# Four more pair units on POOL and VectorE, with symmetric pair sums and a new order of work

**Profile.** The page is one execution under the profiler, slowest core; times in us unless marked ns, Lnnn a source line. Parts: engine busy times, 40 slices in busy tenths (PEclk is TensorE's granted clock), DMA queues, the critical chain, the costliest instruction groups (busy, mean ns, idle before and its releaser), DMA issues.

```text
span 56.0 us, 1017 instructions
## 1 busy us (share of the span) xinstructions
PE 50.3 (90%) x336; PEld 28.7 (51%) x336; DVE 44.0 (79%) x79; ACT 34.6 (62%) x73; POOL 39.4 (70%) x30
## 2 busy tenths in 40 slices
PE   4999559999999999999999999999999999899500
PEld 2338359888873835616623233236643743599400
DVE  0020798999899879999998997999997886999800
ACT  0190713949841969769989975999977994140000
POOL 1000092775999999999999999999999999600000
PEclk9999999999999999999999999999999999999999
DMA  0568999600000000000000000000000310000592
GB/s 0 146 117 293 328 387 375 233 10 0 0 0 0 6 0 12 0 0 0 0 0 0 6 0 0 0 12 0 0 0 0 124 63 0 0 0 0 186 313 63
DMA packets 3684, 3.74 MB, mean 67 GB/s; under 512 B 352, under 2 KB 2912, under 8 KB 3680
## 3 DMA queue, kind: packets, MB, share of 16 engines
q1 hardware_dynamic: 3104, 3.23, 17.5%
q10 hardware_dynamic: 576, 0.46, 2.7%
HBM read 2.64 MB, written 1.05 MB: 66 GB/s over the span
## 4 chain that ended last, share of the span: by engine, by line
POOL 43%; PE 19%; DVE 12%; DMA 8%; POOLq 6%; issue 4%; SPq 1%; DVEq 0%
POOL pairs L281 36%; PE z_ps L691 13%; DMA x_sb<-xT_in 8%; POOLq L58 6%; POOL low L273 5%; DVE pair_sum L528 4%; PE lin_ps L731 3%; DVE y L576 2%; PE z_ps L756 2%; POOL uT L261 2%; DVE y L584 2%; DVE sum_ps L455 1%; POOL x2T L268 1%; DVE x L569 1%; PE z_ps L686 1%
## 5 line engine op out<-in xcount | busy, mean ns | idle before, releaser
L281 POOL TENSOR_TENSOR pairs<-aT 128x1024 f32<-128x1024 f32 x16 | 30.1, 1910 | 1.0 <-ACT aT L345 1.0
L357 ACT ACTIVATE h<-z_ps 128x512 f32<-128x512 f32 x41 | 21.7, 611 | 4.7 <-PE z_ps L763 2.5
L528 DVE TENSOR_REDUCE pair_sum<-pairs 128x32 f32<-128x1024 f32 x16 | 18.9, 1211 | 0.9 <-POOL pairs L281 0.9
L778 PE MATMUL sum_ps<-h,gather_sb 128*32 128x512 f32 x96 | 12.4, 602 | 0.0
L255 POOL TENSOR_TENSOR xq<-x_sb,qe 128x256 f32<-128x256 f32 (+1 forms) x5 | 3.9, 791 | 7.9 <-ACT qe L327 7.9
L691 PE MATMUL z_ps<-zT,wl_sb 128*128 128x256 f32 x24 | 5.7, 382 | 1.2 <-DVE zT L482 1.2
L759 PEld LDWEIGHTS z_ps<-high,pick_r 32*128 32x128 f32 x44 | 2.4, 181 | 7.8 <-ACT h L357 5.7
L678 PE MATMUL z_ps<-const-bfloat16-1.0 128*128 128x512 bf16 (+1 forms) x20 | 5.3, 440 | 0.8 <-PEq L927 0.8
L759 PE MATMUL z_ps<-high,pick_r 32*128 32x512 f32 x44 | 5.9, 495 | 0.0
L731 PE MATMUL lin_ps<-wl_sb,uT 128*128 128x256 f32 x24 | 5.9, 388 | 0.0
L691 PEld LDWEIGHTS z_ps<-zT,wl_sb 128*128 128x128 f32 x24 | 4.4, 190 | 2.0 <-issue 1.5
(11 more groups left out here) (57 smaller groups left out, 56.0 us busy)
## 6 DMA issues: line engine op xcount, KB each, us to landing
outT<-y SPq DMA_DIRECT2D x3, 256.0 KB, 2.3
wl_sb<-w_lin_in SPq DMA_DIRECT2D x2, 256.0 KB, 5.5
x_sb<-xT_in SPq DMA_DIRECT2D x2, 256.0 KB, 5.9
x_sb<-xT_in ACTq DMA_DIRECT2D x2, 128.0 KB, 5.3
x_sb<-xT_in SPq DMA_DIRECT2D x2, 128.0 KB, 5.1
pick_sb<-pick_in SPq DMA_DIRECT2D x1, 256.0 KB, 5.8
outT<-y SPq DMA_DIRECT2D x2, 128.0 KB, 2.4
wl_sb<-w_lin_in SPq DMA_DIRECT2D x1, 128.0 KB, 4.8
```

What stands on the lines that cost most here:

```text
L281: nc.gpsimd.tensor_tensor(pairs[:, n % SLOTS, :, :], rows.unsqueeze(2).to_broadcast([P, N, N]), rows.unsqueeze(1).to_broadcast([P, N, N]), ...
L357: nc.scalar.activation(h[:, k % RING * STRIPS + s, :], z_at(k, s)[:, :], ACT.Relu).then_inc(s_h_act, 1)
L528: nc.vector.tensor_reduce(pair_sum[:, n * N:(n + 1) * N], pairs[:, n % SLOTS, :, :], mybir.AxisListType.X, ALU.add, apply_absolute_value=T ...
L778: mm = nc.tensor.matmul(sum_ps[s * N:(s + 1) * N, :], gather_sb[:, c, :], h[:, k % RING * STRIPS + s, :], start=(c == 0), stop=(c == CHUNK ...
```

**Starting point.**

| | before |
|---|---|
| median of three runs | 57.71 us (57.61 to 57.77) |
| time of the profiled execution | 58.04 us |
| its span, first to last instruction | 56.0 us |
| TensorE (PE) busy | 50.3 us, 336 matmuls |
| VectorE (DVE) busy | 44.0 us, 79 instructions |
| POOL busy | 39.4 us, 30 instructions |
| ScalarE (ACT) busy | 34.6 us, 73 instructions |
| granted TensorE clock, mean | 1.000 |

**Reference program.**

```python
def layer0(v, q, W3, b3, W2, b2):
    q_emb = relu(q @ W3 + b3)
    x = (n * v + sum(v, axis=1, keepdims=True)) * q_emb[:, None, :]
    return relu(x @ W2 + b2)

def layer1(v, q, W1, b1, W2, b2, W3, b3):
    qe = relu(q @ W3 + b3)
    pairs = (v[:, :, None, :] + v[:, None, :, :]) * qe[:, None, None, :]
    h = relu(einsum('nijd,de->nije', pairs, W1) + b1)
    return relu(sum(h, axis=2) @ W2 + b2)

x = x + layer0(x, cond, ...)
x = x + layer1(x, cond, ...)
```

**Modification.** The second feature half of the last tile of the last group (four batches, one feature half: four units) leaves the TensorE way and is formed and added up like group 0. So group 3 has 384 columns instead of 512 on the TensorE way. Units are taken in twos (a twin). POOL forms of each unit a block of all 32 rows by the upper 16 columns and a block of the lower 16 rows by the lower 16 columns, 768 sums; VectorE reads the first block a second time, the other way round, so that it still adds 1,024 values per unit. Four of the seven strips that VectorE cut go to ScalarE. The orders of all engines are changed. The diff, cut to its core:

```diff
-SLOTS = 8
+SLOTS = 5
 UNITS = KD * GB
+HALF = N // 2
+BLOCKS = N + HALF
+TWINS = UNITS // 2
+
+MORE_AT = LAST
+MORE = STRIPS
+MORE_TWINS = MORE // 2
...
-ON_VECTOR = [(), (), (1,), (), (3,), (3,), (1, 2), (0,), (), (), (1,), ()]
+ON_VECTOR = [(), (), (), (), (2,), (), (1,), (), (), (), (1,), ()]
...
                 at = slice(k * GR, (k + 1) * GR)
-                pool.wait_ge(s_pair_sum, (k + 1) * GB)
+                pool.wait_ge(s_pair_sum, (k + 1) * TWINS)
...
             def low_part(g):
                 pool.wait_ge(s_high[g], 1)
-                nc.gpsimd.tensor_tensor(low[:, g, :], a2[:, g, :], high[:, g, :],
+                n = width(g)
+                nc.gpsimd.tensor_tensor(low[:, g, 0:n], a2[:, g, 0:n], high[:, g, 0:n],
                                         ALU.subtract).then_inc(s_low[g], 1)
 
-            def pair(n):
-                rows = aT[:, n * N:(n + 1) * N]
-                pool.wait_ge(s_aT, n // GB + 1)
+            def more_linear():
+                pool.wait_ge(s_more_sum, 1)
+                pool.wait_ge(s_a_more, 2)
+                nc.gpsimd.tensor_tensor(more_mix[:, :].rearrange("p (m i) -> p m i", i=N),
+                                        a_more[:, :].rearrange("p (m i) -> p m i", i=N),
+                                        more_sum[:, :].unsqueeze(2).to_broadcast([P, MORE, N]),
+                                        ALU.add).then_inc(s_more_mix, 1)
+
+            def more_total():
+                pool.wait_ge(s_pair_sum, 2 * (TWINS + MORE_TWINS))
+                pool.wait_ge(s_more_mix, 1)
+                nc.gpsimd.tensor_tensor(x2T_more, pair_sum[:, W:], more_mix[:, :], ALU.add).then_inc(s_x2_more, 1)
+
+            def pair_block(n, at, rows, cols):
+
+                both = aT[:, 2 * n * N:2 * (n + 1) * N].rearrange("p (u i) -> p u i", u=2)
+                shape = [P, 2, rows.stop - rows.start, HALF]
+                return nc.gpsimd.tensor_tensor(pairs[:, n % SLOTS, :, at, :],
+                                               both[:, :, rows].unsqueeze(3).to_broadcast(shape),
+                                               both[:, :, cols].unsqueeze(2).to_broadcast(shape), ALU.add)
+
+            def pair_upper(n):
+                if n < TWINS:
+                    pool.wait_ge(s_aT, 2 * n // GB + 1)
+                else:
+                    pool.wait_ge(s_a_more, 1)
                 if n >= SLOTS:
-                    pool.wait_ge(s_pair_sum, n - SLOTS + 1)
-                nc.gpsimd.tensor_tensor(pairs[:, n % SLOTS, :, :],
-                                        rows.unsqueeze(2).to_broadcast([P, N, N]),
-                                        rows.unsqueeze(1).to_broadcast([P, N, N]),
-                                        ALU.add).then_inc(s_pair, 1)
+                    pool.wait_ge(s_pair_sum, 2 * (n - SLOTS + 1))
+                pair_block(n, slice(0, N), slice(0, N), slice(HALF, N)).then_inc(s_pair, 1)
+
+            def pair_lower(n):
+                if n < TWINS:
+                    pool.wait_ge(s_aT, 2 * n // GB + 1)
+                else:
+                    pool.wait_ge(s_a_more, 1)
+                if n >= SLOTS:
+                    pool.wait_ge(s_pair_sum, 2 * (n - SLOTS + 1))
+                pair_block(n, slice(N, BLOCKS), slice(0, HALF), slice(0, HALF)).then_inc(s_pair, 1)
...
             gated(0, 1)
             gated(1, 0)
             gated(1, 1)
+            gated(2)
             gated(3)
-            gated(2)
-            pair(0)
-            pair(1)
+            pair_upper(0)
+            pair_lower(0)
+            pair_upper(1)
             low_part(1)
-            pair(2)
-            pair(3)
+            pair_lower(1)
+            pair_upper(2)
+            pair_lower(2)
             gated1(3)
-            pair(4)
-            pair(5)
+            pair_upper(3)
+            pair_lower(3)
             low_part(2)
-            pair(6)
+            pair_upper(4)
+            pair_lower(4)
+            pair_upper(5)
+            pair_lower(5)
             low_part(3)
-            pair(7)
-            pair(8)
-            pair(9)
-            pair(10)
-            pair(11)
-            pair(12)
+            pair_upper(6)
+            pair_lower(6)
+            pair_upper(7)
+            pair_lower(7)
+            pair_upper(8)
+            pair_lower(8)
             own_sum(0)
-            pair(13)
-            pair(14)
-            pair(15)
+            pair_upper(9)
+            more_linear()
+            pair_lower(9)
+            more_total()
...
+            def more_rows():
+                act.wait_ge(s_a2[MORE_AT], 1)
+                nc.scalar.activation(aT[:, W:], more_ps, ACT.Identity, bias=quarter_b1[:, 1:2],
+                                     scale=0.25).then_inc(s_a_more, 1)
+
+            def more_scaled():
+
+                act.wait_ge(s_a2[MORE_AT], 1)
+                nc.scalar.activation(a_more[:, :], more_ps, ACT.Identity, bias=eight_b1[:, :],
+                                     scale=8.0).then_inc(s_a_more, 1)
...
             first()
+            gates(0)
             shifted(0, 0)
-            gates(0)
             shifted(0, 1)
             gates(1)
+            shifted(2, 0)
+            shifted(3, 0)
             shifted(1, 0)
+            shifted(1, 1)
+            pick_parts()
+            own_rows(0)
             shifted1(0, 0)
-            shifted(1, 1)
-            shifted(3, 0)
-            shifted(2, 0)
-            own_rows(0)
             shifted1(1, 0)
-            pick_parts()
+            own_rows(1)
+            high_part(1)
+            shifted(3, 1)
             shifted(2, 1)
-            own_rows(1)
-            shifted(3, 1)
-            high_part(1)
+            shifted1(1, 1)
             cut(0, 0)
...
+            shifted1(2, 0)
+            shifted1(2, 1)
             cut(1, 0)
+            shifted1(3, 0)
             cut(1, 1)
+            shifted1(0, 1)
             cut(1, 2)
-            shifted1(3, 0)
             cut(1, 3)
-            shifted1(2, 0)
             cut(2, 0)
+            cut(2, 1)
             cut(2, 2)
             cut(2, 3)
             high_part(2)
             cut(3, 0)
-            shifted1(2, 1)
+            shifted1(3, 1)
             cut(3, 1)
             cut(3, 2)
             cut(3, 3)
+            more_rows()
...
             cut(4, 1)
-            cut(4, 2)
+            cut(4, 3)
+            more_scaled()
             cut(5, 0)
             cut(5, 1)
             cut(5, 2)
+            cut(5, 3)
             cut(6, 0)
+            cut(6, 2)
+            turned(1)
             cut(6, 3)
+            cut(7, 0)
             cut(7, 1)
             cut(7, 2)
...
             cut(9, 2)
-            shifted1(0, 1)
-            shifted1(1, 1)
...
                     act.wait_ge(s_sum, k - RING + 1)
-                nc.scalar.activation(h[:, k % RING * STRIPS + s, :], z_at(k, s)[:, :], ACT.Relu).then_inc(s_h_act, 1)
+                n = quad_width(k)
+                nc.scalar.activation(h[:, k % RING * STRIPS + s, 0:n], z_at(k, s)[:, 0:n],
+                                     ACT.Relu).then_inc(s_h_act, 1)
...
@@ -518,20 +603,43 @@
                 if g == 1:
                     dve.wait_ge(s_b, 16)
                 dve.wait_ge(s_lin1[g], PER)
-                nc.vector.tensor_tensor(a2[:, g, :].rearrange("p (t d) -> p t d", t=PER),
-                                        lin_ps[:, :].rearrange("p (t d) -> p t d", t=PER),
-                                        b1_sb[:, :].unsqueeze(1).to_broadcast([P, PER, D]),
-                                        ALU.add).then_inc(s_a2[g], 1)
-
-            def add_up(n):
-                dve.wait_ge(s_pair, n + 1)
-                nc.vector.tensor_reduce(pair_sum[:, n * N:(n + 1) * N], pairs[:, n % SLOTS, :, :],
...
...
+
+            def sums_of(n, rows):
+                return pair_sum[:, 2 * n * N:2 * (n + 1) * N].rearrange("p (u i) -> p u i", u=2)[:, :, rows]
+
+            def add_up_upper(n):
+
+                dve.wait_ge(s_pair, 2 * n + 1)
+                nc.vector.tensor_reduce(sums_of(n, slice(HALF, N)),
+                                        pairs[:, n % SLOTS, :, 0:N, :].rearrange("p u i j -> p u j i"),
                                         mybir.AxisListType.X, ALU.add,
                                         apply_absolute_value=True).then_inc(s_pair_sum, 1)
 
+            def add_up_lower(n):
+
+                dve.wait_ge(s_pair, 2 * n + 2)
+                two = pairs[:, n % SLOTS, :, :, :].rearrange("p u (b i) j -> p u i b j", i=HALF)[:, :, :, 0::2, :]
+                nc.vector.tensor_reduce(sums_of(n, slice(0, HALF)), two, mybir.AxisListType.XY, ALU.add,
+                                        apply_absolute_value=True).then_inc(s_pair_sum, 1)
+
+            def more_total():
+                dve.wait_ge(s_a_more, 1)
+                nc.vector.tensor_reduce(more_sum[:, :], aT[:, W:].rearrange("p (m i) -> p m i", i=N),
```

(191 more changed lines are left out.)

**Effect.** Slower: a run takes 10.1% more time than it did.

| | before | after |
|---|---|---|
| median | 57.67 us (57.61 to 57.77, 4 runs) | 63.55 us (62.90 to 63.84, 4 runs) |
| after / before | | 1.1015 (95% interval 1.0942 to 1.1087) |
| time and span of the profiled execution | 58.04 and 56.0 us | 63.84 and 61.8 us |
| VectorE (DVE) busy | 44.0 us | 52.1 us |
| POOL busy | 39.4 us | 38.9 us |

The account below looks back on a forecast made before the run. POOL, TensorE and VectorE were taken as nearly full from 16 to 48 us, the end hanging on the last pair units. VectorE's 0.2 to 0.3 us and 0.2 us at the start gave 57.71 - 0.4 = 57.3 us (56.4 to 58.3).

Parts of the forecast that it names:

- VectorE, the failed step: VectorE's reductions and strips: four more units cost 4.8 us, four fewer strips give back 2.8 us, about +1.8 us in all.
- POOL: POOL's forming of pair units: 30.6 us falls to 28.7 us, small additions take back 0.7 us, ends about 1.2 us earlier.
- Strips to ScalarE: Four strips move to ScalarE, busy 7.37 and 7.00 of 8 us; TensorE's fewer columns mostly even out with that.
- The strongest way to the other side: Middle: ScalarE holds TensorE back, VectorE waits without idle time in reserve, 58.2 us; slower in all had chance 0.31.
- The small gain: Whole kernel: 57.71 - 0.4 = 57.3 us; faster by over 0.3% with chance 0.52.
- idle time partly filled: VectorE, 16 to 48 us: extra work fits into 2.66 us idle; some 0.6 us waits stay, 0.2 to 0.3 us gained.
- 0.2 us at the start: Start: second half-sum of x moves behind the first gated product, half of 0.76 us, of which 0.2 us counted.

**Why the prediction was wrong.**

The prediction said 57.3 us (56.4 to 58.3), a small gain; 63.55 us were measured. The main cause is one price. For every two units VectorE reads the upper block (all 32 rows by the upper 16 columns) a second time, by columns, so that the values lie 64 bytes apart, and such a reduction of 1,024 values takes 1.90 us instead of the 1.21 us of one read along its rows. Ten of them are 6.9 us more on an engine that had 2.66 us to spare between 16 and 48 us. With nothing but these ten readings put in row order (so that they add up other values than the result needs, but as many) the kernel took 57.02 us (0.9907 of before, 0.9864 to 0.9949), which is 6.5 us less than with them.

- *VectorE, the failed step.* The prediction said that VectorE still adds 1,024 values per unit, so four more units cost 4 x 1.21 = 4.8 us, and its work grows by 1.8 us. The count was right, the price wasn't: it came from rows of a reduction whose values lie next to each other, and half of the changed kernel's reductions (ten of twenty) are not like that. VectorE's busy time grew by 52.1 - 44.0 = 8.1 us. With the readings in row order it grew by 45.4 - 44.0 = 1.4 us, near the 1.8 forecast. That columns are dear by themselves shows in the kernel before: with its squares read by columns, and all else as it was, it took 67.47 us (1.1699 of before), at 1.95 us for a reduction.
- *POOL.* Forecast: its pair work falls by 1.9 us, it ends 1.2 us earlier and no longer sets the end. The pair work fell from 30.1 to 29.1 us, since a block of 512 sums takes 1.05 us and not half of the 1.92 us that one of 1,024 takes. In the changed kernel VectorE waits for no block, so POOL did cease to set the end. With the readings in row order POOL's last block ended at 47.5 us instead of 48.5, 1.0 us earlier, and VectorE waited 0.9 us for its blocks. With all 1,024 sums formed for twenty units and everything read by rows, POOL's pairs take 37.5 us and the kernel 65.09 us (one run), so the saving on POOL is needed for the four units.
- *Strips to ScalarE.* The strongest way to the other side was said to be ScalarE holding TensorE back. It didn't: at the longest of TensorE's waits for it, 1.75 us, ScalarE had itself been waiting 2.27 us for VectorE. With the readings in row order ScalarE was fuller (8.00, 7.54 and 7.34 of 8 us in the stretches from 16 to 40 us, against 7.84, 4.96 and 6.15), and TensorE was busy throughout these stretches. The kernel got slower by VectorE's own work.
- *TensorE's clock.* It wasn't foreseen. TensorE's weight loads paused 1.75 us before 32.8 us, waiting by way of ScalarE for VectorE, and the granted clock, 1.00 until 32 us, averaged 0.57 from 32 to 40 us, so it was mostly at the lower of its levels, 1.2 GHz. That is a consequence first of all: in row order the clock stays at 1.00 from 16 to 48 us. With the addition of b1 for the last group moved ahead of two reductions, TensorE's pause moved on to the next result that VectorE owed it, and the time was 63.53 us, the same. Nor does the low clock seem to cost much. VectorE idles only 0.88 us between 16 and 56 us, so it can hardly have cost the middle of the kernel more than that. And of the kernel before with its squares read by columns, a run with a mean clock of 1.000 took 67.41 us, and two with 0.948 and 0.947 took 67.23 and 67.52 us. No run held the clock up in the changed kernel itself.
- *The small gain.* The prediction's other terms (idle time partly filled, 0.2 us at the start) summed to -0.4 us; with the columns read in row order the kernel is 0.74 us below the kernel before that ran beside it (57.76 us), 1% of its time. This supports the sum without proving each term. At the start, the way from the first half-sum to the first gated product is 0.22 us shorter in the changed kernel, near the 0.2 us counted, but TensorE's use of that product then waited last for a transfer of weights, and the start was not tried alone.

The Trainium skill has a rule that fits the price: its page "Advanced Engine Details and Errata", section "Memory Cachelines", says that SBUF works in lines of 16 bytes and that at least two reads have to fall into a line to hide its latency. The runs agree: a step of 8 bytes (two 4-byte values per 16 bytes) took 1.21 us, steps of 16, 32, 64, 68 and 128 bytes took 2.08, 2.07, 1.90, 1.94 and 1.95 us (16, 32 and 68 bytes in one run each).

**What to carry to other kernels.**

Take the price of an instruction only from a row with the same access pattern: equal counts and types don't make equal times. When a symmetric or transposed re-reading is to save work on one engine, price the re-reading on the engine that does it, here 0.69 us on VectorE against 2 x 1.91 - 1.92 - 1.05 = 0.85 us on POOL for two units, and ask which of the two has the slack. And let the producer write so that the innermost step of VectorE's reading is at most 8 bytes for 4-byte values, the widest that was free here.

**What the runs showed of the hardware.**

- VectorE's reduction of 128 x 1,024 float values from SBUF takes 1.21 us with a step of 4 or 8 bytes and 1.90 to 2.08 us with one of 16, 32, 64, 68 or 128 bytes, 57% to 72% more. Between 8 and 16 bytes the price jumps, and beyond 16 bytes it doesn't rise with the step. The step need not be a power of two (68 bytes: 1.94 us).
- The page "SBUF — State Buffer" of the Trainium skill, section "Door 1: The DMA port swizzle (why `[64,N]` ≈ `[32,N]`)", names 4 fp32 values as the distance that is free. With a step of 4 values (16 bytes) the reduction took 2.08 us here and with a step of 2 values 1.21 us; for this reduction the measurement decides.
- The reduction over two dimensions at once, in runs of 16 values next to each other (the results for the lower 16 rows), takes 1.21 us, like one run of 32.
- POOL's addition of two broadcast operands takes 1.92 us for 1,024 values and 1.05 us for 512, and the readings by columns on VectorE at the same time didn't slow it down (1,487 ns mean of both forms with them, 1,495 ns without).
- TensorE's mean granted clock fell to 0.947 or 0.948 in two runs of one kernel and stayed at 1.000 in a third, and the three took 67.52, 67.23 and 67.41 us: in this kernel, in which VectorE sets the pace, the lower clock didn't show in the time.
